# GNN layer stack on one core: GpSimd's work reordered, batch norm interleaved, last projection by passes

### What does this kernel compute?

```python
# N = 256 nodes, D = 512 features, E = 4352 edges; each layer is x = x + layer(relu(layernorm(x)))
# layer 0: out = dw0*h + dw1*A h + dw2*A^2 h + dw3*A^3 h, h = x @ W + b, A = row-normed 0/1 adjacency; relu
# layer 1: 8 heads: Wx = x @ Ws[h] + Wb[h]; score = leaky_relu(Wx[dst]@a1 + Wx[src]@a2 + a_b); softmax per dst; weighted sum
# layer 2 (mean neighbours, then batch norm over the nodes)
mean_nb = segment_sum(x[src], dst) / max(deg, 1)
h = relu(mean_nb @ W_l.T + b_l + x @ W_r.T)
out = (h - mean(h, 0)) * rsqrt(var(h, 0) + 1e-5) * gamma + beta
# layer 3 (weighted sum of neighbours)
agg = segment_sum(x[col] * edge_weight[:, None], row)
out = agg @ weight.T
```

### What was edited?

- GpSimd's program: the low parts of `wr` and `wl` come first, then `mat_low`, then its edge parts of chunks 1 and 2; the low parts of only two of the four blocks of `w3` come at the very end, behind layer 3's `h_lo`. The other two `w3` blocks (`w3_last`) and the edge part `dst_hot` of chunk 1 go to VectorE.
- ScalarE: the high parts of `wl` move ahead, into layer 1. In the batch norm the relu of block m+1 is issued ahead of the root of block m.
- TensorE: `weigh_edges` ahead of and between layer 2's steps is cut differently (15, 17, 20, then one tile after each of the first three blocks of the batch norm's transposes; 23 to 33 stay behind them). The reciprocal degrees' row comes after layer 1's transposes. The score vectors use all 48 columns of an enlarged `a_s` (each head vector three times) instead of 4 columns. The last projection goes pass by pass over all pieces, with the low weights' pass at the end.

```diff
             pool.wait_ge(S["counts_pe"], NT)
-            pool.wait_ge(S["dstw_ok"], 1)
-            scaled_part(dst_hot, dst_hot, ew_scale, "dstw_ok", 1)
+            low_weights(wr_s, wr_part, "wr_hi", "wr_lo", KT, last=2)
+            low_weights(wl_s, wl_part, "wl_hi", "wl_lo", KT, last=3)
+            low_weights(wr_s, wr_part, "wr_hi", "wr_lo", KT, first=2)
+            low_weights(wl_s, wl_part, "wl_hi", "wl_lo", KT, first=3)
+            pool.wait_ge(S["mat_hi"], 1)
+            nc.gpsimd.tensor_tensor(mat_part[1][:], cnt_mean[:], mat_part[0][:].bitcast(F32), ALU.subtract).then_inc(S["mat_lo"], 1)
+            pool.wait_ge(S["mat_lo"], 1)
             pool.wait_ge(S["srclo_ok"], 1)
             scaled_part(src_lo, src_hot, ew_lo, "srclo_ok", 1)
             pool.wait_ge(S["srchi_ok"], 1)
             scaled_part(src_hot, src_hot, ew_hi, "srchi_ok", 1)
+            pool.wait_ge(S["dstw_ok"], 2)
             scaled_part(dst_hot, dst_hot, ew_scale, "dstw_ok", 2)
             scaled_part(src_lo, src_hot, ew_lo, "srclo_ok", 2)
             scaled_part(src_hot, src_hot, ew_hi, "srchi_ok", 2)
-            low_weights(wr_s, wr_part, "wr_hi", "wr_lo", KT)
-            pool.wait_ge(S["mat_hi"], 1)
-            nc.gpsimd.tensor_tensor(mat_part[1][:], cnt_mean[:], mat_part[0][:].bitcast(F32), ALU.subtract).then_inc(S["mat_lo"], 1)
-            pool.wait_ge(S["mat_lo"], 1)
-            pool.wait_ge(S["h_lo"], NT)
-            low_weights(wl_s, wl_part, "wl_hi", "wl_lo", KT)
-
-            low_weights(w3_s, w_part, "w3_hi", "w3_lo", KT)
+            pool.wait_ge(S["h_lo"], 2 * NT)
+            for k in range(2):
+                pool.wait_ge(S["w3_hi"], KT)
+                nc.gpsimd.tensor_tensor(w_part[1][:, k], w3_s[:, k], w_part[0][:, k].bitcast(F32), ALU.subtract).then_inc(S["w3_lo"], 1)
+                pool.wait_ge(S["w3_lo"], k + 1)
...
             layernorm_act(1)
+            split_wl(1, 3)
...
             split_wr(2, 4)
+            split_wl(3, 4)
             act.wait_ge(S["cntmean_ok"], 1)
...
             nc.scalar.activation(warm[:], eps_s[:], ACT.Sqrt).then_inc(S["warm_ok"], 1)
-            split_wl(1, KT)
...
-            for m in range(KT):
+            def rectified_features(m):
+
                 act.wait_ge(S["l2_pe"], m + 1)
                 nc.scalar.activation(r_s[:, m, :], bank[4 + m][:, 0:N], ACT.Relu,
                                      bias=cols_s[:, CGB + m:CGB + m + 1]).then_inc(S["relu_ok"], 1)
+
+            def feature_deviation(m):
+
                 act.wait_ge(S["bn_ok"], m + 1)
                 nc.scalar.activation(bn_sd[:, m:m + 1], bn2[:, m, 1:2], ACT.Sqrt, bias=eps_s[:, 0:1]).then_inc(S["bnsd_ok"], 1)
+
+            rectified_features(0)
+            for m in range(KT):
+                if m + 1 < KT:
+                    rectified_features(m + 1)
+                feature_deviation(m)
                 if m:
                     normed_features(m - 1)
             normed_features(KT - 1)
...
             layernorm_dve(1, relu=False)
-            dve.wait_ge(S["rdegb_pe"], 1)
-            dve.wait_ge(S["cnt_act"], NT)
-            nc.vector.tensor_tensor(cnt_mean[:], cnt[:], bank[1][:, 0:N].unsqueeze(1).broadcast_to([P, NT, N]), ALU.mult
-                                    ).then_inc(S["cntmean_ok"], 1)
+            target_part(1)
...
+            for n in (2, 3):
+                nc.vector.tensor_tensor(w_part[1][:, n], w3_s[:, n], w_part[0][:, n].bitcast(F32), ALU.subtract).then_inc(S["w3_last"], 1)
...
-                        last = nc.tensor.matmul(own_heads(bank[3][:, k * SV:(k + 1) * SV], n), wsT_s[:, n, k * P:(k + 1) * P],
-                                                own_heads(a_s[:, n, :], n), start=(k + n == 0), stop=True, skip_group_check=True)
+                        last = nc.tensor.matmul(bank[3][:, k * SC:(k + 1) * SC], wsT_s[:, n, k * P:(k + 1) * P], a_s[:, n, :],
+                                                start=(k + n == 0), stop=(n == KT - 1), skip_group_check=True)
...
-            weigh_edges(6, 16)
+            weigh_edges(6, 15)
             transpose_h(2, "h2T_pe")
-            weigh_edges(16, 18)
+            weigh_edges(15, 17)
             aggregate_T(2, (0, 1), "agg2_pe")
...
-            weigh_edges(18, 23)
+            weigh_edges(17, 20)
             for m in range(KT):
                 pe.wait_ge(S["y_ok"], m + 1)
                 for t in range(NT):
                     last = nc.tensor.transpose(bank[t][:, m * P:(m + 1) * P], y_s[:, m, t * P:(t + 1) * P], ident)
                     if m == KT - 1:
                         last.then_inc(S["yT_pe"], 1)
+                if m < KT - 1:
+                    weigh_edges(20 + m, 21 + m)
 
             weigh_edges(23, ET)
             
 
             aggregate_T(3, (4, 5), "agg3_pe")
-            pe.wait_ge(S["w3_hi"], 1)
-            pe.wait_ge(S["w3_lo"], KT)
-
-            def project_3(piece, k_half):
+            def project_3(piece, passes):
 
                 t, a, b, out_bank = PIECES[piece]
-                for i, (x_part, part) in enumerate(THREE):
-                    pe.wait_ge(S[("agg3_hi", "agg3_lo")[x_part]], k_half + 1)
-                    for k in range(2 * k_half, 2 * k_half + 2):
+                for i, (x_part, part) in passes:
+                    if part:
+                        pe.wait_ge(S["w3_lo"], 2)
+                        pe.wait_ge(S["w3_last"], 2)
+                    for k in range(KT):
+                        if k % 2 == 0:
+                            pe.wait_ge(S[("agg3_hi", "agg3_lo")[x_part]], k // 2 + 1)
                         last = nc.tensor.matmul(bank[out_bank][:, a:b], xT_part[x_part][:, k, t * P:(t + 1) * P], w_part[part][:, k, a:b],
                                                 start=(k + i == 0), stop=(k == KT - 1 and i == 2))
...
-            for piece, k_half in ((0, 0), (1, 0), (0, 1), (1, 1), (2, 0), (2, 1)):
-                project_3(piece, k_half)
+            pe.wait_ge(S["w3_hi"], KT)
+            for passes in ([(0, (0, 0))], [(1, (1, 0))]):
+                for piece in range(len(PIECES)):
+                    project_3(piece, passes)
+            for piece in range(len(PIECES)):
+                project_3(piece, [(2, (0, 1))])
```

More of the change, by code:

```diff
@@ L55, in gnn_program @@
     SV = 2 * H
+    SC = 3 * SV
     ZB = 4
@@ L132, in gnn_program @@
         cols_s = sb("cols_s", [P, cols.shape[1]])
-        a_s = sb("a_s", [P, KT, SV])
+        a_s = sb("a_s", [P, KT, SC])
         b0_b = rows_s[:, 0:D]
@@ L226, in gnn_program @@
                      "sq0_ok", "v_pe", "v_zero", "vb_ok", "h0T_ok", "h1T_pe", "h1T_hi", "h1T_lo", "ws_hi", "ws_lo", "wr_hi", "wr_lo",
-                     "w3_hi", "w3_lo", "v_hi", "v_lo", "tu_pe", "tu_ok", "tuT_pe", "tuT_ok", "tuT_lo",
+                     "w3_hi", "w3_lo", "w3_last", "v_hi", "v_lo", "tu_pe", "tu_ok", "tuT_pe", "tuT_ok", "tuT_lo",
                      "ones_ok", "zeros_ok", "ub_pe", "zmax_ok", "top_ok",
@@ L302, in _, with low_weights @@
             pool.wait_ge(S["mask_ok"], 1)
-            def low_weights(raw, part, high_ok, low_ok, steps=1, first=0):
-                for k in range(first, KT):
+            def low_weights(raw, part, high_ok, low_ok, steps=1, first=0, last=KT):
+                for k in range(first, last):
                     pool.wait_ge(S[high_ok], min(k + 1, steps))
@@ L681, in _ @@
             layernorm_dve(1, relu=False)
-            dve.wait_ge(S["rdegb_pe"], 1)
-            dve.wait_ge(S["cnt_act"], NT)
-            nc.vector.tensor_tensor(cnt_mean[:], cnt[:], bank[1][:, 0:N].unsqueeze(1).broadcast_to([P, NT, N]), ALU.mult
-                                    ).then_inc(S["cntmean_ok"], 1)
+            target_part(1)
             dve.wait_ge(S["v_pe"], 1)
             dve.wait_ge(S["v_zero"], 1)
-            v_ps = bank[3][:, 0:KT * SV].rearrange("p (k c) -> p k c", k=KT)
-            nc.vector.tensor_copy(v_slot[:, 0:KT, 0:4:2, :], v_ps.unsqueeze(2).broadcast_to([P, KT, 2, SV])).then_inc(S["v_hi"], 1)
+            v_ps = bank[3][:, 0:KT * SC].rearrange("p (k s c) -> p k s c", k=KT, c=SV)
+            vb_ps = bank[3][0:1, KT * SC:KT * SC + SV]
+            nc.vector.tensor_copy(v_slot[:, 0:KT, 0:4:2, :], v_ps[:, :, 0:2, :]).then_inc(S["v_hi"], 1)
             dve.wait_ge(S["ld_rows"], 16)
-            nc.vector.tensor_tensor(vb_s[:], bank[3][0:1, KT * SV:(KT + 1) * SV], ab_b[0:1], ALU.add).then_inc(S["vb_ok"], 1)
+            nc.vector.tensor_tensor(vb_s[:], vb_ps, ab_b[0:1], ALU.add).then_inc(S["vb_ok"], 1)
             dve.wait_ge(S["v_hi"], 1)
-            nc.vector.tensor_tensor(v_slot[:, 0:KT, 4, :], v_ps, v_slot[:, 0:KT, 0, :].bitcast(F32), ALU.subtract).then_inc(S["v_lo"], 1)
+            nc.vector.tensor_tensor(v_slot[:, 0:KT, 4, :], v_ps[:, :, 2, :], v_slot[:, 0:KT, 0, :].bitcast(F32), ALU.subtract
+                                    ).then_inc(S["v_lo"], 1)
             dve.wait_ge(S["vb_ok"], 1)
@@ L701, in _ @@
```

(39 more changed lines are left out.)

### What does the profiler show before the change?

The page is one execution under the profiler, slowest core; times in us unless marked ns, Lnnn a source line. Parts: engine busy times, 40 slices in busy tenths (PEclk is TensorE's granted clock), DMA queues, the critical chain, the costliest instruction groups (busy, mean ns, idle before and its releaser), DMA issues.

```text
span 105.9 us, 1838 instructions
## 1 busy us (share of the span) xinstructions
PE 95.0 (90%) x657; PEld 75.2 (71%) x657; DVE 77.5 (73%) x190; ACT 63.3 (60%) x142; POOL 50.3 (47%) x48
## 2 busy tenths in 40 slices
PE   5999998999999999799899999999998339979990
PEld 2476772753499666688799879999996126859890
DVE  3899989899766739999967789944994459922241
ACT  3869628679273797999994187894106556523100
POOL 6008998007005999999992004999992000000000
PEclk9999999999999999999999999999999985999999
DMA  2999999950000000000000000000000000000013
GB/s 56 312 311 415 350 385 391 381 216 4 3 0 0 0 6 0 0 0 0 0 0 6 0 0 0 0 9 0 0 3 0 0 0 0 6 0 0 0 66 132
DMA packets 5001, 8.08 MB, mean 76 GB/s; under 512 B 1152, under 2 KB 1408, under 8 KB 4992
## 3 DMA queue, kind: packets, MB, share of 16 engines
q1 hardware_dynamic: 4704, 7.44, 20.0%
q10 hardware_dynamic: 288, 0.52, 1.6%
HBM read 7.44 MB, written 0.52 MB: 75 GB/s over the span
## 4 chain that ended last, share of the span: by engine, by line
PE 40%; DVE 28%; ACT 15%; POOL 7%; issue 3%; DMA 2%; DVEq 0%; ACTq 0%; POOLq 0%
PE banks L876 12%; POOL ew_hi L274 7%; PE banks L1124 5%; ACT src_lo L378 5%; DVE prod L711 4%; PE banks L955 4%; PE banks L1060 4%; DVE src_hot L575 4%; PE banks L911 3%; PE banks L990 3%; DVE dst_hot L569 2%; DVE src_hot L569 2%; ACT l_normed L505 2%; DMA edges_i<-in_edges 2%; DVE src_lo L575 2%
## 5 line engine op out<-in xcount | busy, mean ns | idle before, releaser
L876 PE MATMUL banks<-src_hot,dst_hot 128*128 128x256 f16 x68 | 17.1, 289 | 0.0
L876 PE MATMUL banks<-src_lo,dst_hot 128*128 128x256 f16 x68 | 17.0, 287 | 0.0
L307 POOL TENSOR_TENSOR wl_low<-w_l2l,wl_high 128x512 fp32r<-128x512 f32 x4 | 6.9, 1730 | 8.8 <-issue 8.5
L274 POOL CAST ew_hi<-ew_man 128x34 f16<-128x34 f32 x1 | 7.2, 7152 | 5.9 <-DVE ew_exp L607 5.9
L378 ACT ACTIVATE src_lo<-src_hot,ew_lo 128x256 f16<-128x256 f16 x16 | 7.3, 575 | 2.6 <-POOL ew_scale L280 2.6
L859 PEld LDWEIGHTS banks<-dst_hot,src_hot 128*128 128x128 f16 x68 | 6.6, 98 | 3.1 <-DVE src_hot L569 1.3
L859 PE MATMUL banks<-dst_hot,src_hot 128*128 128x256 bf16 x68 | 8.7, 278 | 0.1
L313 POOL TENSOR_TENSOR dst_hot<-dst_hot,ew_scale 128x512 bf16<-128x512 bf16 x5 | 5.2, 1046 | 7.3 <-DVE h L549 7.0
L876 PEld LDWEIGHTS banks<-src_hot,dst_hot 128*128 128x128 bf16 x68 | 7.2, 106 | 1.4
L897 PE MATMUL banks<-w_l,prod 128*128 128x512 f32 x16 | 8.0, 591 | 0.0
L876 PEld LDWEIGHTS banks<-src_lo,dst_hot 128*128 128x128 bf16 x68 | 6.9, 102 | 1.4
(11 more groups left out here) (205 smaller groups left out, 263.7 us busy)
## 6 DMA issues: line engine op xcount, KB each, us to landing
w_l<-in_w SPq DMA_DIRECT2D x1, 1024.0 KB, 7.2
w_l<-in_ws SPq DMA_DIRECT2D x1, 1024.0 KB, 9.5
probs<-in_ws_T SPq DMA_DIRECT2D x1, 1024.0 KB, 11.2
w_l2l<-in_wl_T SPq DMA_DIRECT2D x1, 1024.0 KB, 12.0
w_l<-in_w_T SPq DMA_DIRECT2D x1, 1024.0 KB, 13.9
w_l<-in_wr_T SPq DMA_DIRECT2D x1, 1024.0 KB, 7.1
rows_s<-in_rows SPq DMA_DIRECT2D x1, 522.0 KB, 10.5
x<-in_x ACTq DMA_DIRECT2D x2, 256.0 KB, 3.0
```

What stands on the lines that cost most here:

```text
L274: nc.gpsimd.tensor_copy(ew_hi[:], ew_man[:]).then_inc(S["pool_own"], 1)
L307: nc.gpsimd.tensor_tensor(part[1][:, k], raw[:, k], part[0][:, k].bitcast(F32), ALU.subtract).then_inc(S[low_ok], 1)
L876: last = nc.tensor.matmul(halves(2)[:, half, :], dst_hot[:, e // 2, half * P:(half + 1) * P, e % 2], part[:, e // 2, :, e % 2], start=(e + ...
```

### How long did it take before?

| | |
|---|---|
| time, median of 3 runs (range) | 109.03 us (108.86 to 109.56) |
| profiled execution: time, span | 107.73 us, 105.9 us |
| busy: PE, DVE, ACT, POOL | 90%, 73%, 60%, 47% |
| chain that ended last: PE, DVE, ACT, POOL | 40%, 28%, 15%, 7% |
| granted clock, mean; 82.0 to 87.6 us; 87.6 to 90.3 us | 0.984; 0.93; 0.51 |
| PE busy in the batch norm's stretch, 82.0 to 87.6 us | 1.97 of 5.60 us |
| last matmul of layer 2's projections starts; first batch-norm statistics start | about 79 us; 78.91 us |
| POOL idle ahead of `wl_low` (to 64.91 us), waiting for `h_lo` | 8.55 us |

### What was predicted before the run?

After the batch norm's chain shortens, TensorE was to set the end of the transposes near 82.7 us. Gains of 4.9 and 1.3 us, together 6.2 us, less costs left 5.3 us: 103.7 us, range 102.4 to 105.6 us.

### What happened to the run time?

The kernel now needs 4.0% less time.

The changed kernel takes 104.21 us (104.17 to 104.26), the kernel before 108.94 us (107.83 to 109.56): ratio 0.960, 95% interval 0.953 to 0.967.

What follows compares the result with a forecast made beforehand.

Steps and rivals of the forecast that it cites:

- First term: Before the batch norm: with GpSimd idle beside them, VectorE's three last edge parts end near 76.4 instead of 79.0 us.
- Second term: Batch norm: relu ahead of root makes a block about 1.3 instead of 2.16 us; TensorE bounds, transposes end 4.9 us earlier.
- The bound itself: End of the transposes: TensorE's own work (projections, six tiles, transposes) ends near 82.7 us and becomes the bound.
- Third term: Behind the transposes: without the idle time the 44 matmuls take 5.0 instead of 6.28 us, 1.3 us less.
- The costs: Against the gain: last projection 0.5 us, late low weights 0 to 0.3 us, ScalarE's extra copy 0.1 to 0.4 us.
- The last projection pass by pass: Kernel's end: needs both halves of the aggregate's high part and stores three pieces in a burst, costing 0.5 us.
- late low weights: Last projection: its last low weights come late from GpSimd, costing 0 to 0.3 us.
- ScalarE's extra copies: Ahead of the attention scores: ScalarE's extra copy costs 0.1 to 0.4 us.
- the wide score vectors: Score vectors' matmuls: wider ones should cost 0.2 us, about repaid by moving the degrees' row.

### Why was the prediction right, and which of its steps were wrong?

The prediction was 103.7 us in a range of 102.4 to 105.6 us; the kernel takes 104.21 us. The total held, in part by luck: in the terms that it added up it forecast 1.9 us too much (5.3 us, where the spans of the traced executions differ by 3.4 us), and 1.3 us came from a fall of the clock that it had not looked at.

**Main cause of the outcome.** Issuing the relu of block m+1 ahead of the root of block m in layer 2's batch norm, alone in the kernel before, gives 104.96 us against 109.09 us, 4.1 us, where the whole change gives 4.9 us. It takes the wait for the relu out of each step of the batch norm's chain (steps of 2.16 us become about 1.05 us), and with the idle time of TensorE goes the half clock that followed it: the 44 weighing matmuls take 5.00 us instead of 6.28 us. Adding the 48-column score vectors gives 103.48 us, and the rest of the change costs 0.7 us on balance (104.21 us). By spans of executions without the early fall of the clock told below: 105.9 us before, 101.6 us with the relus and the wide vectors, 102.5 us with everything. The rest is not without effect where the relus are missing: the changed kernel with the old order of relus and roots takes 106.17 us, 2.9 us less than the kernel before. There too the 44 matmuls take 5.00 us, with single tiles of weighing matmuls among the transposes (not tried by themselves), the edge parts are short and the wide vectors prevent the early fall. The gains overlap, so they cannot be added.

**First term, VectorE's edge parts end near 76.4 us: mechanism right, end wrong.** The prediction said that, with GpSimd idle, VectorE's last three edge parts (one-hot rows scaled by the edge weights) would shrink from 6.2 us in all to about 3.5 us. They took 3.6 us, and unrelated GpSimd work put beside them again made them 1.66, 2.33 and 2.21 us and the kernel 1.5 us slower. The Trainium skill ("SBUF — State Buffer", section "SBUF: two separate sides") states that VectorE and GpSimd share a port pair that one instruction holds as an exclusive lock, for VectorE when its instruction has two SBUF inputs and GpSimd's reads SBUF; the trace agrees in that a VectorE instruction that reads PSUM kept 0.68 us beside GpSimd while a four-column one that reads only SBUF went from 0.17 to as much as 1.11 us. One overlap does not show it: the part that the prediction took as its price with GpSimd idle, at 24.54 us in the kernel before, in truth lay beside GpSimd's `mask` (23.96 to 25.90 us) and still took 1.22 us, like one at 26.25 us with GpSimd idle (1.21 us). So the price was right and its reading was not. But the parts ended at 77.96 us, not 76.4 us, as everything from the attention's end on came 1.5 us later. The step that failed was to price GpSimd's work only where it left, and not where it went. Ahead of layer 2 GpSimd now works until 59.40 instead of 56.36 us, beside the attention of layer 1; there an addition of VectorE went from 0.41 to 1.25 us and two instructions of four columns from 0.17 to 0.89 us and from 0.63 to 1.11 us. With GpSimd's edge parts left out of the changed kernel it takes 103.03 us, 1.2 us less, and the last three edge parts of VectorE begin 1.35 us earlier. That removes more GpSimd work than the change had added there, so it does not measure the cost of the new order alone. What was gained beside the edge parts, 1.5 us, was given back in the attention.

**Second term, the relus: right in kind.** The prediction said about 1.3 us a block, set by ScalarE, and that TensorE would then set the pace, with the transposes ending near 82.7 us. With the relus alone a block takes 1.05 us, and VectorE's small instructions set it. In the changed kernel TensorE does set the pace (after the change ScalarE's relus wait for the projections, 4.3 us in four waits), but from a start 1.5 us later and so to 84.55 us: 3.1 us gained and not 4.9 us. With roots ahead of relus again in the changed kernel the steps are 2.17 us and the time 106.17 us, 1.96 us more. The bound itself was sound: with GpSimd's edge parts left out, and so nearly without the delay, TensorE works through to 83.20 us. But as the delay came, freeing VectorE gave nothing beyond the relus: in the kernel before with the relus ahead and wide score vectors, GpSimd still beside the edge parts, the transposes end at 84.58 us. Freeing VectorE without the relus, with the delay, brings them only to 86.49 us.

**Third term, the clock behind the batch norm: 1.3 us forecast, 1.28 us measured** (6.28 against 5.00 us for the 44 matmuls).

**The costs: too small at the end, and two of them zero.** The last projection pass by pass was priced at 0.5 us, with up to 0.3 us for late low weights. Measured in the traces, from the last aggregation's start (90.25 us without the new order, 90.22 us with it) to the end of the span: 11.3 us against 12.3 us, so about 0.9 us. About half is ahead of the last addition's end (99.49 against 99.95 us), the rest behind it (2.1 against 2.5 us), where three stores are issued within 1.34 us. The late low weights cost nothing: GpSimd had finished them at 92.73 us, and TensorE came to them at about 97.4 us. No kernel was run with this order alone undone; the 0.9 us are read, not tried. ScalarE's extra copies, priced at 0.1 to 0.4 us, cost nothing: the attention's first scores start at 40.18 us against 40.23 us.

**What the prediction did not have: the clock in layer 1.** It priced the wide score vectors (the matmuls that make the attention's score vectors, with 48 instead of 4 columns each) as a cost of 0.2 us. That is what they cost in TensorE's chain (4.70 against 4.47 us), but they are worth more than 1 us wherever they prevent a fall of the clock. With 4 columns a matmul the granted clock falls to 0.50 about 34 us into the kernel in the traces of the changed kernel with narrow vectors (105.47 us, 1.26 us more) and of the kernel with the relus alone, and the mean clock of all eight runs of the two is 0.967 to 0.984. With 48 columns the mean clock was 0.995 or more in all runs of all kernels that had them. The profiled execution of the kernel before (107.73 us, clock 0.984) shows only the low clock behind the batch norm, while many of its other executions took about 109 us at a mean clock of 0.952. That fits the same early fall on top: with the relus alone, in a kernel that is the same as the one before up to the batch norm, the trace with the early fall has the edge parts 1.37 us later at a mean clock of 0.967, and 107.73 and 1.37 us make 109.10 us, as the two losses of clock (0.016 and 0.033) make 0.951. It would explain why the medians differ by 4.7 us and the spans by only 3.4 us. No execution of the kernel before with both falls was traced, so this last step is inferred. Nor was it found what decides in the kernel before whether the clock falls early: by their mean clocks it did in five of seven executions on one chip and in two of eight on another.

In sum, by spans: 5.3 us were forecast and 3.4 us came, 1.8 us less on the way to the transposes' end and 0.1 us from the rest. The prediction took its 5.3 us off the median of 109.03 us, though it had worked them out from an execution of 107.73 us; the other 1.3 us between the medians fit the early fall of the clock.

### What carries over to other kernels?

Work of GpSimd that leaves one stretch lands in another: look up, in the trace, which SBUF-only VectorE instructions run there and whether the chain of waits goes through them. In a chain of small steps over two engines, first ask which engine holds an instruction that is ready behind one that still waits, as ScalarE held the next block's relu behind the root; that reordering cost nothing and gave most of this gain. When the times of a kernel spread by a per cent or fall in groups, compare the mean granted clock of each run before taking one profiled execution as the baseline.

### What did the runs show of the hardware that was not expected?

TensorE's granted clock can fall to half (1.2 instead of 2.4 GHz) while the profile shows TensorE busy all the time. In the narrow-vector kernels PE was busy 3.00 of 3.00 us over 30 to 33 us, and the clock fell between 33 and 35 us, in the last of the score vectors' 40 matmuls of 4 columns or right behind them (eight weighing matmuls stand among them). In the traced execution of the kernel before, with the same matmuls, it did not fall. The same matmuls with 48 columns take nearly the same time (the 32 of them 268 against 245 ns each by the modelled ends, 0.82 against 0.79 us for eight in the chain) and the clock stayed up in all 20 runs of the five kernels that had them. The two forms also differ in how their columns are laid out and summed up; the number of columns was not varied by itself. The Trainium skill ("TensorE: Matmul & The Clock Gate", section "The HAM clock gate") ties the gate to how busy TensorE has been; here busy time alone did not decide: both forms show the same 3.00 of 3.00 us over 30 to 33 us, and the clock fell in two of three traces with 4 columns and in none of five with 48.
